# Router weights as TensorE products, second-norm transposes in the first strips, and patches transposed in 64-row tiles

## The chip, the cores and the metric

The kernel runs on one core of a Trainium2 chip. The metric is the device time of one execution in microseconds (us). A core has TensorE (PE in the profile; PEld is its weight load), VectorE (DVE), ScalarE (ACT), GpSimd (POOL) and SyncE (SP), which issues most DMAs. TensorE reads on-chip memory (SBUF) and writes its results to PSUM, which has eight banks of 512 f32 per partition; GpSimd doesn't touch PSUM. Engines run their own instruction streams in order and wait for each other by semaphores.

## What is computed

Eight images of 64 channels by 64 by 64 pass a tower with one block. An involution makes 3x3 taps for every pixel out of the image and applies them; the result is 4096 tokens of 64 features per image, with a class token ahead. Then retention (attention without softmax, with a decay) and a routed feed-forward stage are added to the tokens, each behind a layer norm. The router takes the 2047 tokens of the largest weight:

```python
h = tok_involution(x)                                # taps = conv2(relu(bn(conv1 x))); 3x3 patches * taps
h = concat([cls_tok, h])
h = h + retention(layernorm(h))
x2 = layernorm(h)
weights = x2 @ wr + br                               # one number per token
_, idx = top_k(weights, k); sel = idx[:, :k - 1]     # k = 2048
y = (gelu(x2[sel] @ w1 + b1) @ w2 + b2) * weights[sel]
h = h + (x2 with y put in place of zero at sel)
```

All numbers are f32.

## The kernel before

Images go in four pairs; the two images of a pair lie in the two halves of the 128 partitions (channels) or side by side in the free dimension (tokens). Each engine has a routine per stage, and `walk` calls them in one order: first (pair 0's involution and first norm), then for each pair retention, the involution of the next pair, and the feed-forward stage of this pair; the last pair has only retention and feed-forward. PE, DVE, ACT and POOL meet by counting semaphores (`s_...`).

**Involution.** The image is cut into 13 strips (`NG`) of five rows. For a strip PE transposes patches of the image (L1256: four transposes of 128 x 126, one for each block of 16 columns, both images at once, into bank `pv` or `pt` by turns), ACT copies them to `patch` (L631), PE makes the taps (L1266), DVE masks them (L805), PE applies them to the patches (L1286), and ACT copies the strip out (L643), one strip behind. In strips 0 to 2 of the looped pairs (pairs 1 to 3) PE also makes the rest of the first convolution (L1213), which ACT takes through relu (L617).

**Second norm of the pair before, in the same strips.** Tokens are normed in quarters: sums on DVE (L768, L775), centring and scaling on POOL and DVE (L477, L486, L788), squares on ACT (L656), the root as a power on POOL (L482). POOL multiplies the normed tokens by the router's weights, spread over the partitions in `wr_b` (L493, `router_product`), DVE adds up the features (L1045, `router_sum`, in strips 1, 2, 4 and 7), and POOL adds tokens and normed tokens to `base` (L501). In strips 5 to 12 PE transposes the normed tokens in eight *fills* of four chunks of 128 tokens (L1233), each read by ACT into `xT` (L672); `xT` is what the feed-forward stage multiplies.

**The router.** A weight becomes two 16-bit keys (`router_keys`, L1060 to L1068). The 2047th largest is found digit by digit: DVE asks how many keys reach each threshold (`ask_digit`: L1092 compares, L1095 adds up), PE adds the counts over the partitions (L1221, `count`), DVE takes the digit (L1102, L1104) and sets the next thresholds (L1083). There are 14 questions (`NREQ`). Digits have three bits, the last two of each half two. Question 0 is asked in strip `FIRST_ASKING`, one further question in each later strip, and PE's count of it stands one strip behind; the rest goes on in the feed-forward stage, mixed on DVE with the first norm of the next pair. There `router_select` turns the answers into the selected weights `wsel`.

**Feed-forward.** For each of 16 pieces (`NQ`) PE makes the hidden values (L1437), ACT takes them through gelu (L705), PE makes the output (L1469, behind a bias product, L1460), ACT reads it (L719), DVE weighs it and adds the base (L1035, L1040). From piece 8 on PE also transposes the next pair's first norm (fills of L1233 into `pv`). Counts of the router stand between the pieces by `NEARLY`, `TWICE` and `LATE`. In the last pair fills 0 to 3 of the second norm stand ahead of the first piece, the other four at pieces 1, 2, 5 and 6, and the router's questions start at piece 4.

The table of that order before:

```python
SUM_STRIPS = (1, 2, 4, 7)
FIRST_ASKING = NG - 5
TWICE, LATE = 9, 4
LATE_FILLS = {1: 4, 2: 5, 5: 6, 6: 7}
NEARLY = 5
```

## Time and profile before

| | |
|---|---|
| three runs | 684.56, 688.64, 689.47 us; median 688.64 |
| the profiled execution | 685.93 us |
| its span, first to last instruction | 684.1 us |
| PE busy | 565.2 us, 83% of the span |
| PE weight loads | 443.5 us, 65% |
| DVE busy | 513.6 us, 75% |
| ACT busy | 341.1 us, 50% |
| POOL busy | 361.6 us, 53% |
| mean granted clock of TensorE | 0.933 of full speed |

The span lies inside the profiled execution; the 1.8 us around it belong to the start and the end of the program. Busy times are sums over engines that run beside each other, so none of them is the time by itself: what counts is which wait ends last in each stage. The granted clock has two levels, 1.2 and 2.4 GHz; a mean between them says for what part of a stretch either was granted. In the order of time the rows give the start, the duration, engine, line, operation, tiles written and read, shapes and count; a bracket at the end is the idle time before and what ended it. Matmuls overlap, so the distance of two starts, not the duration, is what a group takes.

### The profile page before, as it was taken

The numbers are of one execution on the slowest core, as the hardware profiler recorded it, in microseconds if no ns is written. First come the engines' busy times: TensorE is split into PE (matmuls) and PEld (weight loads), VectorE is DVE, ScalarE is ACT, GpSimd is POOL, SyncE is SP. The second block draws the span as 40 slices with busy tenths as digits, with TensorE's granted clock in tenths as the row PEclk, the third lists the DMA queues.
The fourth block names the chain that finished last, engine by engine and source line by source line (L and its number), as shares of the span: only waits on it lengthen the run. The fifth ranks groups of instructions, "written<-read, shape, count | busy, mean of one in ns | idle before, by whom it ended". The sixth has DMA issues, their size and how long they took to land. (4 is left out here: it accounts for less than half of the span.)

```text
span 684.1 us, 21481 instructions
## 1 busy us (share of the span) xinstructions
PE 565.2 (83%) x8664; PEld 443.5 (65%) x8664; DVE 513.6 (75%) x1179; ACT 341.1 (50%) x652; POOL 361.6 (53%) x255
## 2 busy tenths in 40 slices
PE   3894289999887989999887989899887989874686
PEld 2483168767765768767766768757765777653565
DVE  1145948977788878966888879966898789867666
ACT  3752323447556734457466724466556632342334
POOL 0000834789516735799327545899138346889000
PEclk9997559999999999999999999999999999987779
DMA  6226010101161421001160511001160410000005
GB/s 201 118 80 155 6 61 3 63 4 38 51 139 24 128 60 66 3 2 49 50 151 22 137 33 64 2 3 59 59 132 3 94 33 3 2 2 1 1 2 124
DMA packets 77669, 38.09 MB, mean 56 GB/s; under 512 B 69382, under 2 KB 76166, under 8 KB 76294
## 3 DMA queue, kind: packets, MB, share of 16 engines
q1 hardware_dynamic: 77314, 36.02, 20.0%
q8 instruction: 70, 1.15, 0.7%
q10 hardware_dynamic: 260, 0.72, 0.3%
q14 instruction: 25, 0.20, 0.1%
HBM read 19.95 MB, written 16.78 MB: 54 GB/s over the span
## 5 line engine op out<-in xcount | busy, mean ns | idle before, releaser
L482 POOL TENSOR_TENSOR st<-st,half 128x16 f32<-128x16 f32 x32 | 96.3, 3011 | 17.9 <-DVE st L777 17.5
L509 POOL TENSOR_TENSOR qk<-terms 128x256 f32<-128x256 f32 x64 | 46.8, 732 | 107.9 <-DVE terms L960 107.9
L705 ACT ACTIVATE terms<-ps,b1t 128x512 f32<-128x512 f32 x128 | 80.7, 683 | 36.7 <-PE ps L1437 36.7
L662 ACT ACTIVATE V<-pa 128x256 f32<-128x256 f32 x61 | 23.5, 385 | 131.7 <-DVE terms L960 114.8
L477 POOL TENSOR_TENSOR xn<-X,st 128x1024 f32<-128x1024 f32 x23 | 43.8, 1904 | 80.9 <-DVE st L770 80.8
L805 DVE TENSOR_TENSOR taps<-ps,cst 126x320 f32<-126x320 f32 (+1 forms) x104 | 45.6, 479 | 48.4 <-PE ps L1266 48.2
L1437 PE MATMUL ps<-xT,w1t 64*128 64x256 f32 x512 | 80.1, 436 | 0.0
L1469 PE MATMUL pa<-w2t,terms 128*64 128x64 f32 x2048 | 76.9, 230 | 0.0
L1303 PE MATMUL pa<-wproj,xT 64*128 64x192 f32 x488 | 58.4, 358 | 19.4 <-ACT V L662 17.6
L1469 PEld LDWEIGHTS pa<-w2t,terms 128*64 128x64 f32 x2048 | 74.1, 146 | 0.0
L958 DVE TENSOR_TENSOR terms<-pa,cos_t 128x512 f32<-128x512 f32 x61 | 42.1, 691 | 22.7 <-PE pa L1303 21.1
L1303 PEld LDWEIGHTS pa<-wproj,xT 64*128 64x128 f32 x488 | 40.5, 192 | 25.2 <-issue 22.9
L486 POOL TENSOR_TENSOR xn<-xn,st 128x1024 f32<-128x1024 f32 x27 | 53.8, 1992 | 1.5
L1437 PEld LDWEIGHTS ps<-xT,w1t 64*128 64x128 f32 x512 | 48.6, 205 | 8.9 <-ACT xT L672 0.3
L998 DVE TENSOR_TENSOR scores<-ps,cst 128x512 f32<-128x512 f32 x64 | 43.6, 681 | 7.9 <-PE ps L1314 7.9
L510 POOL TENSOR_TENSOR qk<-terms 128x256 f32<-128x256 f32 x64 | 48.0, 751 | 0.0
L617 ACT ACTIVATE y<-pa,bn 128x160 f32<-128x160 f32 (+1 forms) x96 | 43.1, 570 | 8.7 <-PE pa L1213 8.2
L1266 PE MATMUL ps<-y,gen_w 64*126 64x128 f32 (+3 forms) x624 | 45.7, 279 | 0.5 <-DVE taps L805 0.5
L1324 PE MATMUL pt<-cst,qk 128*128 128x128 f32 x256 | 42.9, 291 | 3.1 <-POOL qk L510 2.9
L1266 PEld LDWEIGHTS ps<-y,gen_w 64*126 64x126 f32 (+1 forms) x624 | 38.6, 186 | 9.5 <-issue 9.5
L719 ACT ACTIVATE yraw<-pa 128x256 f32<-128x256 f32 x64 | 24.6, 385 | 36.8 <-PE pa L1469 27.2
L1357 PE MATMUL ps<-V,scores 128*64 128x64 f32 x1024 | 41.2, 223 | 0.0
(178 smaller groups left out, 1245.8 us busy)
## 6 DMA issues: line engine op xcount, KB each, us to landing
X<-h_scratch SPq DMA_DIRECT2D x32, 256.0 KB, 4.7
out_dram<-yraw SPq DMA_DIRECT2D x32, 256.0 KB
h_scratch<-strip SPq DMA_DIRECT2D x48, 160.0 KB, 1.8
sq<-in_x_dram SPq DMA_DIRECT2D x7, 1024.0 KB, 5.0
yraw<-in_x_dram SPq DMA_DIRECT2D x1, 1024.0 KB, 7.4
cos_t<-in_position_tables_dram SPq DMA_DIRECT2D x1, 1024.0 KB, 4.9
sin_t<-in_position_tables_dram SPq DMA_DIRECT2D x1, 1024.0 KB, 7.1
cst<-in_small_constants_dram ACTq DMA_DIRECT2D x1, 695.5 KB
```

What stands on the lines that cost most here:

```text
L477: nc.gpsimd.tensor_tensor(quarter(xn, q), quarter(X, q), each_feature(stat(q, 1)), ALU.subtract).then_inc(s_cent, 1)
L482: nc.gpsimd.tensor_tensor(st[:, q, 4, :], st[:, q, 3, :], half[:, 0:2 * CQ], ALU.pow).then_inc(s_rstd, 1)
L486: nc.gpsimd.tensor_tensor(quarter(xn, q), quarter(xn, q), each_feature(stat(q, 4)), ALU.mult).then_inc(s_norm, 1)
L509: nc.gpsimd.tensor_tensor(o[:, :, 0, :, :], a[:, :, 0, :, :], b[:, :, 0, :, :], ALU.subtract)
L510: nc.gpsimd.tensor_tensor(o[:, :, 1, :, :], a[:, :, 1, :, :], b[:, :, 1, :, :], ALU.add).then_inc(s_qk, 1)
L705: nc.scalar.activation(hid[:, k % 2, h, :, :], ps[:, 2 * (k % 2):2 * (k % 2) + 2, 256 * h:256 * h + 256], ACT.Gelu_apprx_tanh, bias=b1t[:, ...
L805: nc.vector.tensor_tensor(taps[0:K, g % 2, u, 0:nh, :].rearrange("p h (b w) -> p h b w", w=WS), ps[0:K, u, 0:nh * W].rearrange("p (h b w) ...
L998: nc.vector.tensor_tensor(RT[:, t % 2, :, :, :], ps[:, 0:2, 0:256].rearrange("p u (c n) -> p u c n", c=2), const("cmask").unsqueeze(1).uns ...
L1266: last = mm(dst[:, rh:nh:3, :], gen_w[us, rh, 0:K], y3[us, HS * g + rh:HS * g + nh:3, :], start=True, stop=True)
L1303: last = mm(projected(j, t)[:, 2 * u:2 * u + 2, :, c, :], xT[us, 2 * t + c, :], wproj[us, :, :, :], start=True, stop=True)
L1437: last = mm(ps[:, 2 * (k % 2) + u, 256 * h:256 * h + 256], w1t[us, 128 * h:128 * h + 128], xT[us, 2 * k:2 * k + 2, :].rearrange("p c l -> ...
L1469: last = mm(pa[l:l + 64, q % 2, 128 * c + 64 * u:128 * c + 64 * u + 64], hid[:, q % 2, h, u, 128 * c + l:128 * c + l + 64], w2t[:, h, :], ...
```

## The change

Six edits hang together.

1. The router's weights become products on PE (`weigh`): for each chunk of 128 tokens `xT` is the stationary operand and `wr_blk` (128 x 2, the router's weights for either image, zero elsewhere) the moving one. POOL's `router_product` and DVE's `router_sum` go; the weights stand in PSUM, where `router_keys` reads them.
2. The second norm's fills move to strips 0 to 6 (`FILLS_AT`, with the PSUM bank of each), the products to strips 4 to 7 (`WEIGHTS_AT`). Fills 0 to 4 share their banks with the first convolution, so fill, convolution and ACT's copies wait for each other there.
3. `FIRST_ASKING` goes from 8 to 7 and `NEARLY` from 5 to 6: one question more is in the strips.
4. Patches are transposed in eight tiles of 64 rows, one per image and column block, and both banks hold one strip (`p_patch`), so that the transposes of a strip wait for ACT's copy of the strip before, where they waited for that of two strips before.
5. POOL makes its last bases only when the keys are made (`keys_made`), and does the third and fourth roots and scalings one after the other.
6. In the last pair fills 0 to 3 stand among the last retention products, the others at pieces 2, 3 and 4, the products at pieces 0, 3 and 4, and questions start at piece 5. The next pair's variances on DVE stand one question later.

```diff
-        SUM_STRIPS = (1, 2, 4, 7)
-        FIRST_ASKING = NG - 5
-        TWICE, LATE = 9, 4
-        LATE_FILLS = {1: 4, 2: 5, 5: 6, 6: 7}
-        NEARLY = 5
+        FIRST_ASKING = NG - 6
+        FILLS_AT = {0: ((0, 0),), 1: ((1, 1),), 2: ((2, 0),), 3: ((3, 1), (4, 0)), 4: ((5, 1),), 5: ((6, 1),),
+                    6: ((7, 1),)}
+        WEIGHTS_AT = {4: (0, 1, 2, 3, 4), 5: (5,), 6: (6,), 7: (7,)}
+        TWICE, LATE = 9, 5
+        LATE_FILLS = {2: (4,), 3: (5,), 4: (6, 7)}
+        LATE_WEIGHTS = {0: (0, 1, 2, 3), 3: (4,), 4: (5, 6, 7)}
+        NEARLY = NG - FIRST_ASKING
...
@@ GpSimd
-            def router_product(j, q):
-                pool.wait_ge(s_norm, at(j, NORMS, LQ + q + 1))
-                pool.wait_ge(s_ss, at(j, NORMS, LQ + q + 1))
-                nc.gpsimd.tensor_tensor(quarter(yraw, q), quarter(xn, q),
-                                        wr_b[:, :].unsqueeze(1).unsqueeze(1).broadcast_to([128, 2, CQ, D]),
-                                        ALU.mult).then_inc(s_prod, 1)
+            def keys_made(j):
+                pool.wait_ge(s_chain, at(j, NCHAIN, NKEYS))
...
@@ VectorE
-            def router_sum(j, q):
-                dve.wait_ge(s_prod, at(j, LQ, q + 1))
-                nc.vector.tensor_reduce(wt[:, :, 1 + CQ * q:1 + CQ * q + CQ], quarter(yraw, q),
-                                        AX.X, ALU.add).then_inc(s_w, 1)
...
-                dve.wait_ge(s_w, at(j, LQ, LQ))
-                link(j, nc.vector.tensor_scalar(wt[:, :, 1:COLS], wt[:, :, 1:COLS], brt[:, 0:1], None, ALU.add))
+                dve.wait_ge(s_w, at(j, NFILL, NFILL))
+                link(j, nc.vector.tensor_scalar(wt[:, :, 1:COLS], weights(j).rearrange("p c u -> p u c"),
+                                                brt[:, 0:1], None, ALU.add))
...
-                variances = {NEARLY + 5 + q: q for q in range(LQ)}
+                variances = {NREQ - 3: (0,), NREQ - 2: (1,), NREQ - 1: (2, 3)}
...
@@ TensorE
+            def weigh(j, n):
+                pe.wait_ge(s_xte, at(j, 2 * NFILL, NFILL + n + 1))
+                for c in range(4 * n, 4 * n + 4):
+                    last = mm(weights(j)[:, c, :], xT[:, c, :], wr_blk[:, :], start=True, stop=True)
+                last.then_inc(s_w, 1)
...
-                        pe.wait_ge(s_patch, at(j, NG, g - 1))
+                        pe.wait_ge(s_patch, at(j, NG, g))
                         for b in range(WB):
-                            last = nc.tensor.transpose(p_patch[g % 2][0:K, 128 * b:128 * b + 128],
-                                                       xblk[:, b, HS * g:HS * g + nh + 2, :].rearrange("p r s -> p (r s)"),
-                                                       const("ident"))
+                            for u in range(2):
+                                us = slice(64 * u, 64 * u + 64)
+                                last = nc.tensor.transpose(p_patch[0:K, b, u, :],
+                                                           xblk[us, b, HS * g:HS * g + nh + 2, :].rearrange("p r s -> p (r s)"),
+                                                           const("ident")[us, us])
...
                         if looped and CONV_AHEAD + k < NCONV:
+                            pe.wait_ge(s_xte, at(jn, 2 * NFILL, NFILL + k))
                             conv(j, CONV_AHEAD + k)
-                        if looped and k >= NG - NFILL:
-                            fill(jn, 1, k - NG + NFILL, pa[:, 1, :])
+                        if looped and k == min(WEIGHTS_AT):
+                            pe.wait_ge(s_xte, at(jn, 2 * NFILL, NFILL + 5))
+                        for n in WEIGHTS_AT.get(k, ()) if looped else ():
+                            weigh(jn, n)
+                        for n, bank in FILLS_AT.get(k, ()) if looped else ():
+                            fill(jn, 1, n, pa[:, bank, :], ahead=1 if n < 6 else 0, conv=j)
```

How the instructions stand on PE in a looped pair's strips. Before, strip 5 with its fill (L1256 patch transposes, L1266 taps, L1233 the fill, L1286 the applies of strip 4):

```order
L1256 MATMUL pt<-cst,xblk 126x128 x4
L1266 MATMUL ps<-y,gen_w 126x2x64 x4
L1266 MATMUL ps<-y,gen_w 126x64 x2
L1233 MATMUL pa<-cst,xn 128x128 x4
L1286 MATMUL ps<-taps,patch 64x5x16 x8
```

Now strip 4, from the end of strip 3 (two fills and its applies) to the applies behind it (L1258 patch transposes, L1268 taps, L1234 the products, L1226 a fill, L1294 applies; the PSUM tiles are all called banks):

```order
L1226 MATMUL pa<-cst,xn 128x128 x8
L1294 MATMUL banks<-taps,patch 64x5x16 x8
L1258 MATMUL banks<-cst,xblk 126x64 x8
L1268 MATMUL banks<-y,gen_w 126x2x64 x4
L1268 MATMUL banks<-y,gen_w 126x64 x2
L1234 MATMUL pa<-wr_blk,xT 128x2 x20
L1226 MATMUL pa<-cst,xn 128x128 x4
L1294 MATMUL banks<-taps,patch 64x5x16 x8
```

Twenty products stand in strip 4 alone, ahead of the sixth fill; strips 5, 6 and 7 have four each, and no fill stands behind strip 6.

On POOL, the involution of a looped pair before, from the end of retention (L477 centring, L486 scaling, L493 router products, L482 roots, L501 bases):

```order
L477 TENSOR_TENSOR xn<-X,st 128x2x8x64
L486 TENSOR_TENSOR xn<-xn,st 128x2x8x64
L493 TENSOR_TENSOR yraw<-xn,wr_b 128x2x512 x2
L482 TENSOR_TENSOR st<-st,half 128x16
L486 TENSOR_TENSOR xn<-xn,st 128x2x8x64
L493 TENSOR_TENSOR yraw<-xn,wr_b 128x2x512
L501 TENSOR_TENSOR base<-X,xn 128x2x512 x2
L482 TENSOR_TENSOR st<-st,half 128x16
L486 TENSOR_TENSOR xn<-xn,st 128x2x8x64
```

And now (L482 centring, L491 scaling, L487 roots, L498 bases):

```order
L482 TENSOR_TENSOR xn<-X,st 128x2x8x64
L491 TENSOR_TENSOR xn<-xn,st 128x2x8x64
L487 TENSOR_TENSOR st<-st,half 128x16
L491 TENSOR_TENSOR xn<-xn,st 128x2x8x64
L487 TENSOR_TENSOR st<-st,half 128x16
L491 TENSOR_TENSOR xn<-xn,st 128x2x8x64
L498 TENSOR_TENSOR base<-X,xn 128x2x512 x4
```

The products are gone, both roots stand ahead of all bases, and the wait for the keys stands between the second and the third base.

On PE, the start of the last pair's feed-forward stage before, from the last retention products (L1357; L1437 hidden values, L1460 bias, L1469 output):

```order
L1357 MATMUL ps<-V,scores 64x64 x8
L1233 MATMUL pa<-cst,xn 128x128 x16
L1437 MATMUL ps<-xT,w1t 128x256 x8
L1233 MATMUL ps<-cst,xn 128x128 x4
L1460 MATMUL pa<-b_split,ones_b 64x256 x2
L1469 MATMUL pa<-w2t,terms 64x64 x16
```

And now, from the last slots of retention on (L1365 retention products, L1322 scores, L1357 the state's part, L1445 hidden values, L1470 bias, L1479 output):

```order
L1226 MATMUL pa<-cst,xn 128x128 x8
L1322 MATMUL banks<-QKT 128x128 x4
L1357 MATMUL banks<-P,QKT 64x64 x8
L1365 MATMUL banks<-V,scores 64x64 x8
L1226 MATMUL pa<-cst,xn 128x128 x8
L1357 MATMUL banks<-P,QKT 64x64 x8
L1365 MATMUL banks<-V,scores 64x64 x8
L1445 MATMUL banks<-xT,w1t 128x256 x4
L1234 MATMUL banks<-wr_blk,xT 128x2 x16
L1445 MATMUL banks<-xT,w1t 128x256 x4
L1470 MATMUL pa<-b_split,ones_b 64x256 x2
L1479 MATMUL pa<-w2t,terms 64x64 x16
```

Sixteen transposes (four fills, two by two) stand ahead of the last two retention slots, and sixteen products behind the first hidden product.

## Rows read from the trace of the kernel before

**Rows 1.** Busy time by stretch: strips of pairs 1 and 2 (columns in the first line).

```profile
core 0: us, PE busy (x) PEld busy (x) DVE busy (x) ACT busy (x) POOL busy (x), PEclk, DMA share, GB/s
156.40:193.20 36.80, 34.93 (x464) 27.23 (x462) 28.91 (x65) 23.83 (x48) 23.89 (x10) 1.00 0.15 50
306.00:344.30 38.30, 36.39 (x464) 28.47 (x462) 29.30 (x65) 23.84 (x48) 23.94 (x10) 0.96 0.14 49
```

**Rows 2.** Order of time, PE, strip 6 of pair 1.

```profile
171.90 0.66 PE L1256 MATMUL ps<-cst,xblk 128*126 128x128 f32 x4
172.48 0.88 PE L1266 MATMUL ps<-y,gen_w 64*126 64x128 f32 x12
173.29 0.66 PE L1233 MATMUL pa<-cst,xn 128*128 128x128 f32 x4
173.88 0.78 PE L1286 MATMUL ps<-taps,patch 126*64 126x80 f32 x16
174.58 0.66 PE L1256 MATMUL pt<-cst,xblk 128*126 128x128 f32 x4
```

**Rows 3.** Order of time, PE, pair 1: the first count, the next pair's first fill.

```profile
183.86 0.20 PE L1221 MATMUL pa<-part,ones_b 128*64 128x14 bf16 x2 [1.87 <-DVE part L1095]
...
220.23 0.92 PE L1233 MATMUL ps<-cst,xn 128*128 128x128 f32 x4
```

**Rows 4.** Order of time, DVE, pair 2: keys, strips with questions, feed-forward steps.

```profile
329.16 1.39 DVE L1060 TENSOR_SCALAR wt<-wt,brt 128x64 f32<-128x64 f32 x1
...
333.36 0.88 DVE L805 TENSOR_TENSOR taps<-ps,cst 126x320 f32<-126x320 f32 x2
...
339.97 0.89 DVE L805 TENSOR_TENSOR taps<-ps,cst 126x320 f32<-126x320 f32 x2
...
342.63 0.75 DVE L805 TENSOR_TENSOR taps<-ps,cst 108x256 f32<-108x256 f32 x2
...
347.34 0.17 DVE L1102 TENSOR_SCALAR pt<-pt 128x6 f32<-128x6 f32 x1 [0.29 <-PE pt L1221]
...
349.82 0.63 DVE L1095 TENSOR_REDUCE part<-qk 128x14 bf16<-128x462 f32 x1
...
360.32 0.17 DVE L1102 TENSOR_SCALAR pt<-pt 128x14 f32<-128x14 f32 x1
...
361.62 1.21 DVE L768 TENSOR_REDUCE st<-X 128x16 f32<-128x1024 f32 x1
```

**Rows 5.** Order of time, POOL, last pair: the four bases.

```profile
622.27 9.26 POOL L501 TENSOR_TENSOR base<-X,xn 128x1024 f32<-128x1024 f32 x4
```

**Rows 6.** Order of time, DVE, last pair: a key, the first question, the last results.

```profile
624.71 2.27 DVE L1063 TENSOR_SCALAR key<-wt 128x66 int32<-128x66 int32 x1
...
633.13 0.63 DVE L1095 TENSOR_REDUCE part<-qk 128x14 bf16<-128x462 f32 x1
...
678.49 0.69 DVE L1035 TENSOR_TENSOR yraw<-yraw,wsel 128x512 f32<-128x512 f32 x1 [1.49 <-ACT yraw L719]
679.22 0.69 DVE L1040 TENSOR_TENSOR yraw<-yraw,base 128x512 f32<-128x512 f32 x1
```

**Rows 7.** Order of time, PE's weight loads, class token: four loads of 128 columns.

```profile
64.78 0.93 PEld L1516 LDWEIGHTS pa<-ccol,w1t 64*128 64x128 f32 x4 [0.46 <-DVE cl L927]
```

**Rows 8.** Busy time by stretch, around those loads; the columns are those of rows 1.

```profile
64.70:65.80 1.10, 1.01 (x6) 1.00 (x6) 0.03 (x1) 0.00 (x0) 0.00 (x0) 0.50 0.85 185
```

**Rows 9.** Order of time, POOL, feed-forward of pair 1: root and scaling of the next pair.

```profile
365.71 2.91 POOL L482 TENSOR_TENSOR st<-st,half 128x16 f32<-128x16 f32 x1 [3.32 <-DVE st L777]
368.70 1.90 POOL L486 TENSOR_TENSOR xn<-xn,st 128x1024 f32<-128x1024 f32 x1
```

**Rows 10.** Order of time, PE, last pair: end of retention, last count, one later piece.

```profile
602.69 0.69 PE L1357 MATMUL ps<-V,scores 128*64 128x64 f32 x16
...
664.72 0.22 PE L1223 MATMUL pt<-tie,tri_b 128*64 128x66 bf16 x2
...
665.40 1.13 PE L1437 MATMUL ps<-xT,w1t 64*128 64x256 f32 x8
...
667.62 1.13 PE L1437 MATMUL ps<-xT,w1t 64*128 64x256 f32 x8
```

More of the change, by code:

```diff
@@ L1187, in ffn @@
                         centre(nx, 0, 3)
-                    if more and n in variances:
-                        ln_var(nx, 0, variances[n])
+                    for q in variances.get(n, ()) if more else ():
+                        ln_var(nx, 0, q)
                 router_select(j)
@@ L1394, in retention @@
                         output(j, k - 3)
+                    if k > NSLOT and is_last(j):
+                        for n in (2 * (k - NSLOT) - 2, 2 * (k - NSLOT) - 1):
+                            fill(j, 1, n, pa[:, n % 2, :], ahead=1)
                     if k == NSLOT + 1:
@@ L1420, in ffn @@
                     pe.wait_ge(s_patch, at(nx, NG, NG))
-                if not more:
-                    for n in range(NFILL // 2):
-                        fill(j, 1, n, pa[:, n % 2, :], ahead=1)
                 asked = NEARLY - 1 if more else 0
@@ L1443, in ffn @@
                         fill(nx, 0, k - NQ + NFILL, pv[:, :])
[L1444 to L1445 removed]
+                    for n in () if more else LATE_FILLS.get(k, ()):
+                        fill(j, 1, n, pv[:, :])
+                    for n in () if more else LATE_WEIGHTS.get(k, ()):
+                        weigh(j, n)
                     if k < NQ and (more or k >= LATE) and asked < NREQ:
```

79 lines of the change are left out of this document (35 added, 44 removed).

## Prediction

> **What bounds the kernel now.** I read the table of stretches first, then the order of time on TensorE (PE), then VectorE (DVE), ScalarE (ACT) and GpSimd (POOL) beside it. Four pairs of images pass; the strips of pairs 1 to 3 (the looped ones) carry the second norm's transposes and the router of the pair before. There PE is full: 34.93 of 36.80 us, clock 1.00 [rows 1]. A strip is four sections with nothing between them [rows 2]: patch transposes 0.58 us, tap products 0.81, a fill (four transposes of tokens) 0.59, the apply products 0.70. The one hole is 1.87 us in strip 9, where PE waits for the router's first question [rows 3]. So PE work added to a strip before that question is paid in full, and work taken off POOL or DVE there is worth nothing by itself.
>
> From that question on, DVE carries a chain: each strip it masks taps and makes one step of the router, 2.66 us from 339.97 to 342.63, of which the step is some 1.8 beside the masks' 0.89 [rows 4]. In the feed-forward stage the chain goes on, mixed with the next pair's first norm, and PE waits for it until the next pair's first fill at 220.23 [rows 3]. After that fill PE is full again. A looped pair is thus measured from its strip 0 (156.4) to that fill: 63.8 us.
>
> The last pair has no strips to hide in. There the chain of router products (POOL), sums, keys and 14 questions (DVE) sets the end: POOL works on its bases from 622.27 to 631.5 [rows 5], and beside it one key operation of DVE takes 2.27 [rows 6], where in a looped pair five of them and a question take 2.8 together [rows 4]. The first question is out only at 633.76 (633.13 + 0.63), the last result is ready at 679.91 [rows 6], and 4 us of store follow.
>
> **The change, part by part.** *Patches.* Four transposes of 128 rows become eight of 64 rows. Eight at the pace of the tap products, whose halves also alternate (12 in 0.81) [rows 2], are 0.54; side by side with half the columns they would be 0.29. The tap products behind them now have the same tile shape, so a change of shape goes as well; I take 0.50, nearest the 0.54, and keep 0.29 and 0.60. 13 strips save 1.0 us in the first involution, where PE is bound too. The single buffer makes strip g's transposes wait for ACT's copy of strip g-1. That copy runs beside the tap products, and these and the applies, 1.5 us of PE work, stand between; queued behind the wait are tap products and with them the masks, so if ACT came late the strip would slip. The close place is strips 0 to 2, where ACT has relus, a square and now the fills' copies; I count 0.2 for all of it, an estimate, and add it nowhere.
>
> *Router weights on PE.* Gone are POOL's products and DVE's sums, hidden in the looped pairs (no PE wait but the 1.87 falls near them). New are 32 products a pair; f32 products show as two matmuls in the trace, so 64, each loading 128 columns of weights to stream two. The trace has nothing like it at full clock. Nearest: four loads of 128 columns with one column streamed, 0.93 us [rows 7], at 0.50, the 1.2 GHz level [rows 8]; 0.235 each, 0.117 at full clock. Bounds: 0.067 (a tap product, halves beside each other) and 0.147 (a fill's transpose) [rows 2]. I take 0.117: 7.5 us a pair, between 4.3 and 9.4.
>
> The Trainium skill ("TensorE: Matmul & The Clock Gate", "LDWEIGHTS (loading the stationary operand)") says that a load's time goes by its columns alone, columns over 1.2 in ns. By it 64 loads are 6.8 us, and the forecast would be some 3 us less.
>
> *A looped pair.* Before, PE had done its work ahead of the first count at 181.99 (183.86 less the wait of 1.87) [rows 3], 25.6 us after strip 0. Until the weights are complete in strip 7 it has, against that, two strips less of transposes, tap products and applies (-2 x 1.39 and -2 x 0.70), 0.08 less in eight strips (-0.6), three more fills (+1.8, the transposes that stood in later strips) and the products (+7.5): 30.0. Behind the weights come six key steps and the first question. Before: 330.55 (the end of the 329.16 row, where POOL's bases stretched the first) to 333.36, 2.8 us [rows 4]; with a short first, 3.1. POOL's wait keeps its last two bases away; behind it in its queue is only the next norm, which waits for loads anyway. So the first question stands at 33.1, where it stood at 27.4 (183.86 - 156.4) [rows 3]. Asking a strip earlier in the order is asking 5.7 us later.
>
> After it the strips hold no fills: PE needs 0.50 + 0.81 + 0.70 and a count, 2.1, but DVE still 2.66. DVE is the bound, PE waits 0.6 a strip. Three steps of 2.66, one of 2.1 (two bits: masks and 1.30, 360.32 to 361.62 [rows 4]) and the last two applies 1.4: 11.4 until the first hidden product, at 44.5. Before it was 36.8 [rows 1].
>
> The feed-forward stage starts one question further: from the first hidden product, one product and a count 1.1; the step with the low halves 3.1 (347.34 to 350.45); two steps of 2.1 with their counts; four sums of 1.3 (the 1.21 row and its mean), a three-bit step 1.8, two of two bits 2.6, a centre and a variance of a sum's size, 2.6 [rows 4]; then POOL's root 2.9 and scaling 1.9 [rows 9]. That is 25.4, and some 0.4 for the last counts: 25.8, before 27.0 (193.2 to 220.2). In it PE waits for the last ordinary count as it does now. The fill comes at 44.5 + 25.8 = 70.3 against 63.8: 6.5 later. Pair 2's strips took 1.5 us more than pair 1's before, at clock 0.96 [rows 1], which I don't add again. Three pairs: 19.5 - 1.5 = +18.0.
>
> *The last pair.* Fills 0 to 3 now stand before the last retention products, so those end 2.1 us after 603.4 (602.69 + 0.69) [rows 10]: 605.5. PE then runs without the old hole: three times hidden and output products (2.22 from 665.40 to 667.62) and two more hidden ones of 1.13 [rows 10], four fills 2.4, the products 7.5, and 1.4 for ACT's copy of fill 6 (an estimate), as fills 6 and 7 share a bank: 20.2, weights at 625.7. Keys and question, with POOL held back until the keys are there: 3.1, so 628.8, 5.0 before 633.76. From the first question to the last count it took 31.0 (633.76 to 664.72) [rows 6, 10] with two fills in between and PE partly at its low level; I take 28. After the last count it took 15.2 to the last result (679.91), with a wait of 1.49 for the last copy out of PE's bank [rows 6]. As counting starts one step later, one hidden product less is left behind the last count, and PE is no longer late: 13.7. End of results 670.5 for 679.9: -9.4.
>
> Sum: -1.0 + 18.0 - 9.4 = +7.6; bounds kept: products -3.2 to +1.9 a pair and in the tail, patches -1.7 to +0.8 by strip 7. Against the profiled execution's own 685.93 us (span 684.1 and 1.8 around it) that is 693.5. The three runs go from 684.56 to 689.47, median 688.64, 2.7 above the profiled one. I leave the forecast at 693.
>
> **The rivals.** *Cheap loads.* If the array loads the products' weights at the tap products' 0.067, weights come 3.2 earlier in each looped pair and in the tail: 693 - 12.8 = 680. For it: tap products do load 126 columns at that pace. Against: there halves alternate, and the cold loads [rows 7], all in one half, don't.
>
> *Patches at half price.* The Trainium skill ("TensorEngine Tiling (Array Packing)", "Theoretical Speedup") gives up to twice the speed for 64-row tiles. As a mechanism of this kernel: eight transposes in 0.29 save another 0.21 a strip, 2.7 in the first involution and 1.7 before each looped pair's weights, but nothing after them, where DVE is the bound: 693 - 7.8 = 685. Against it: loads stay at 126 columns.
>
> *The clock falls in the products.* In strip 4, forty loads in a row stream two columns each, for 4.7 us. Pair 2's strips had the same wait as pair 1's and granted 0.96 [rows 1], so a small hole suffices at times. At the 1.2 GHz level the burst costs up to 4.7 more, and the slow stretch behind a hole cost 1.5; 1.5 to 6.2 a pair, half-way 3.8. Three pairs and 1.6 in the tail: 693 + 13 = 706. It decides if the clock of strips 4 to 5 is under 0.9.
>
> *The tail decides.* If the looped pairs' extra PE time were hidden, as when PE had slack that its modelled ends cover, only the tail and the first involution are left: 685.9 - 10.4 = 675.5. Against it: back-to-back starts [rows 2].
>
> **How the numbers follow.** Forecast 0.38, clock 0.22, cheap loads 0.18, half-price patches 0.12, tail decides 0.10. A measurement of this kernel tells about 1% (6.9 us) from no change, so that faster is below 679 and slower above 693 in terms of the profiled execution, or 682 and 695.5 by the median; the forecast lies near the upper edge, and I split its chance: 0.19 same, 0.18 slower, 0.01 faster. Clock: 0.21 slower, 0.01 same. Cheap loads: 0.10 faster, 0.08 same. Patches: 0.10 same, 0.02 faster. Tail decides: 0.09 faster, 0.01 same. Sums 0.22 faster, 0.39 same, 0.39 slower. The range of 8 in 10 goes from 676, between the tail case and cheap loads, to 706, the clock case. The forecast's own range is 688 to 698.
>
> **What would show it.** In the new profile: products at 0.117 a matmul and 4.7 in strip 4; patch transposes near 0.50 a strip; the first question 33 us after strip 0, then DVE without holes and PE with 0.6 us waits in strips 8 to 12; 70 us from strip 0 to the next pair's first fill; key steps of 0.2 in the last pair, and its results over some 10 us earlier, counted from its retention. The forecast is wrong if the looped stretch stays under 67 us, or if PE doesn't wait in strips 8 to 12.

## The result and the profile after

The changed kernel takes 709.43 us (median of four, 707.84 to 711.25) where the kernel before takes 686.6 beside it: ratio 1.0315, 95% interval 1.0276 to 1.0355. It is slower, by more than the forecast of 693 said, and just outside the range that ended at 706. The page of its profile, first lines:

```profile
span 706.0 us, 22365 instructions
## 1 busy us (share of the span) xinstructions
PE 590.3 (84%) x9128; PEld 476.1 (67%) x9128; DVE 486.3 (69%) x1165; ACT 337.9 (48%) x652; POOL 322.8 (46%) x239
```

DVE and POOL lost 27 and 39 us of work, as the change meant them to, and PE gained 25. The span is 21.9 longer than the 684.1 of before. Where they went, from the orders of time of the two profiled executions (a looped pair from its strip 0 to the next pair's first fill, as in the prediction):

| stretch | before | after | predicted change | measured change |
|---|---|---|---|---|
| start to pair 1's strip 0 | 156.4 | 155.8 | -1.0 | -0.7 |
| pair 1 | 63.8 | 75.8 | | +12.0 |
| pair 2 | 65.4 | 74.5 | | +9.1 |
| pair 3 | 64.0 | 73.9 | | +10.0 |
| three pairs | 193.2 | 224.3 | +18.0 | +31.1 |
| last looped fill to the end | 163.1 | 154.7 | -9.4 | -8.4 |

The miss is in the looped pairs. The table of stretches, columns as in rows 1: first the three looped pairs from strip 0 to the first hidden product, which answer to [rows 1], then strips 4 and 5 of pair 2 cut where the clock falls, then the piece of the feed-forward stage behind count 6.

```profile
155.76:202.81 47.05, 42.67 (x582) 36.93 (x581) 24.31 (x65) 22.87 (x48) 18.95 (x8) 0.89 0.12 40
317.18:362.73 45.55, 41.17 (x581) 35.73 (x580) 24.30 (x65) 22.83 (x48) 18.95 (x8) 0.93 0.12 41
477.33:522.83 45.50, 41.14 (x581) 35.64 (x580) 24.33 (x65) 22.83 (x48) 18.95 (x8) 0.92 0.12 42
...
330.60:333.50 2.90, 2.90 (x28) 2.90 (x27) 0.89 (x2) 0.03 (x1) 2.90 (x2) 1.00 0.19 62
333.50:340.30 6.80, 6.80 (x54) 6.30 (x55) 0.00 (x0) 1.63 (x3) 2.94 (x2) 0.50 0.02 6
...
367.20:370.70 3.50, 3.43 (x44) 3.01 (x44) 1.83 (x6) 0.39 (x1) 0.00 (x0) 0.57 1.30 235
```

The stretch that took 36.8 to 38.3 us takes 45.5 to 47.1, and the granted clock in it is 0.89 to 0.93. The two rows in the middle show where that comes from in pair 2: PE works at 1.00 without a gap (2.90 of 2.90) on strip 4's products, then without a gap at 0.50, the 1.2 GHz level, for 6.8 us. The order of time on PE there and on to the next pair's first fill, pair 2; it answers to [rows 2, 3]. L1258 are patch transposes, L1268 taps, L1234 products, L1226 fills, L1294 applies, L1211 counts, L1445 hidden values:

```profile
330.58 6.03 PE L1234 MATMUL pa<-wr_blk,xT 128*128 128x2 f32 x40
336.47 1.09 PE L1226 MATMUL pa<-cst,xn 128*128 128x128 f32 x4
337.50 1.34 PE L1294 MATMUL banks<-taps,patch 126*64 126x80 f32 x16
338.76 0.69 PE L1258 MATMUL banks<-cst,xblk 64*126 64x64 f32 x8
339.25 1.37 PE L1268 MATMUL banks<-y,gen_w 64*126 64x128 f32 x12
...
342.02 0.77 PE L1294 MATMUL banks<-taps,patch 126*64 126x80 f32 x16
342.73 0.46 PE L1258 MATMUL banks<-cst,xblk 64*126 64x64 f32 x8
343.03 0.82 PE L1268 MATMUL banks<-y,gen_w 64*126 64x128 f32 x12
...
351.35 0.20 PE L1211 MATMUL pa<-part,ones_b 128*64 128x14 bf16 x2 [1.53 <-DVE part L1087]
...
354.00 0.20 PE L1211 MATMUL pa<-part,ones_b 128*64 128x14 bf16 x2 [0.72 <-DVE part L1087]
...
362.73 1.13 PE L1445 MATMUL banks<-xT,w1t 64*128 64x256 f32 x8
...
367.27 0.20 PE L1211 MATMUL banks<-part,ones_b 128*64 128x14 bf16 x2 [2.22 <-DVE part L1087]
...
386.59 0.19 PE L1211 MATMUL banks<-part,ones_b 128*64 128x2 bf16 x2 [2.12 <-DVE part L1114]
...
391.71 0.55 PE L1226 MATMUL banks<-cst,xn 128*128 128x128 f32 x3
```

Strip 4's products take 5.89 us, from 330.58 to 336.47. Behind them every section is slow: the applies 1.26 us from start to start (337.50 to 338.76), the patch transposes 0.49; some 4 us later, at full clock, the same two take 0.71 and 0.30. The first count stands at 351.35, 34.2 us after strip 0 (317.18), the first hidden product at 45.5, the next pair's fill at 74.5. In pair 1 the low stretch was 10.2 us long, the first count at 35.7.

Keys on DVE, first in pair 2, then in the last pair, and the last result; they answer to [rows 4, 6]:

```profile
348.11 0.28 DVE L1050 TENSOR_SCALAR wt<-pa,brt 128x64 f32<-128x64 f32 x1
...
350.66 0.63 DVE L1087 TENSOR_REDUCE part<-qk 128x14 bf16<-128x462 f32 x1
...
657.03 0.28 DVE L1050 TENSOR_SCALAR wt<-banks,brt 128x64 f32<-128x64 f32 x1 [11.84 <-PE banks L1234]
657.35 0.20 DVE L1054 TENSOR_SCALAR key<-wt 128x66 int32<-128x66 int32 x1
...
701.05 0.69 DVE L1035 TENSOR_TENSOR yraw<-yraw,base 128x512 f32<-128x512 f32 x1
```

The slow key of before (2.27 us beside POOL's bases) takes 0.20, and the first question is out 3.2 us after the weights, as in the looped pair. That part of the change did what it says.

### The profile page after: what moved, and what is told of

It reads as the page before. It is cut to its first block, busy times and chain, and to the rows that moved or that the text cites. A ratio compares the mean times of both kernels' runs of the same rounds, so it can differ in the third digit from the quotient of the medians.

```text
span 706.0 us, 22365 instructions
## 1 busy us (share of the span) xinstructions
PE 590.3 (84%) x9128; PEld 476.1 (67%) x9128; DVE 486.3 (69%) x1165; ACT 337.9 (48%) x652; POOL 322.8 (46%) x239
## 4 chain that ended last, share of the span: by engine, by line
PE 52%; DVE 27%; issue 10%; POOL 5%; ACT 4%; DMA 1%; DVEq 0%; SPq 0%; POOLq 0%; ACTq 0%
PE banks L1445 7%; PE pa L1479 6%; PE pa L1311 5%; DVE st L765 4%; PE pa L1203 4%; PE banks L1294 4%; PE pa L1234 4%; PE banks L1268 4%; DVE qk L1084 3%; POOL st L487 3%; PE banks L1226 3%; PE banks L1365 2%; DVE terms L956 2%; PE pa L1226 2%; PE banks L1322 2%
## 5 line engine op out<-in xcount | busy, mean ns | idle before, releaser
L487 POOL TENSOR_TENSOR st<-st,half 128x16 f32<-128x16 f32 x32 | 96.2, 3010 | 44.6 <-DVE st L774 44.6
L802 DVE TENSOR_TENSOR taps<-banks,cst 126x320 f32<-126x320 f32 (+1 forms) x104 | 45.6, 480 | 88.7 <-PE banks L1268 88.7
L702 ACT ACTIVATE terms<-banks,b1t 128x512 f32<-128x512 f32 x128 | 80.7, 684 | 40.1 <-PE banks L1445 40.1
L1445 PE MATMUL banks<-xT,w1t 64*128 64x256 f32 x512 | 80.7, 438 | 0.6 <-issue 0.6
L1479 PE MATMUL pa<-w2t,terms 128*64 128x64 f32 x2048 | 78.2, 233 | 0.0
L482 POOL TENSOR_TENSOR xn<-X,st 128x1024 f32<-128x1024 f32 x23 | 43.8, 1903 | 72.3 <-DVE st L767 72.2
L1479 PEld LDWEIGHTS pa<-w2t,terms 128*64 128x64 f32 x2048 | 75.3, 148 | 0.0
L498 POOL TENSOR_TENSOR base<-X,xn 128x1024 f32<-128x1024 f32 x16 | 37.3, 2351 | 55.9 <-DVE hi L1059 55.9
L1311 PEld LDWEIGHTS pa<-wproj,xT 64*128 64x128 f32 x488 | 40.0, 190 | 25.8 <-issue 23.7
L1445 PEld LDWEIGHTS banks<-xT,w1t 64*128 64x128 f32 x512 | 48.6, 204 | 9.1 <-issue 0.7
L491 POOL TENSOR_TENSOR xn<-xn,st 128x1024 f32<-128x1024 f32 x27 | 53.4, 1978 | 1.5
L995 DVE TENSOR_TENSOR scores<-banks,cst 128x512 f32<-128x512 f32 x64 | 43.7, 682 | 8.9 <-PE banks L1322 8.9
L1268 PE MATMUL banks<-y,gen_w 64*126 64x128 f32 (+3 forms) x624 | 46.7, 286 | 0.6 <-DVE taps L802 0.6
L641 ACT ACTIVATE strip<-banks 128x320 f32<-128x320 f32 (+1 forms) x52 | 22.6, 435 | 49.1 <-PE banks L1294 48.1
L1332 PE MATMUL banks<-cst,qk 128*128 128x128 f32 x256 | 42.5, 289 | 3.1 <-POOL qk L511 2.9
L1268 PEld LDWEIGHTS banks<-y,gen_w 64*126 64x126 f32 (+1 forms) x624 | 42.3, 201 | 1.2 <-issue 0.7
```

Source lines behind the costliest of these rows:

```text
L482: nc.gpsimd.tensor_tensor(quarter(xn, q), quarter(X, q), each_feature(stat(q, 1)), ALU.subtract).then_inc(s_cent, 1)
L487: nc.gpsimd.tensor_tensor(st[:, q, 4, :], st[:, q, 3, :], half[:, 0:2 * CQ], ALU.pow).then_inc(s_rstd, 1)
L491: nc.gpsimd.tensor_tensor(quarter(xn, q), quarter(xn, q), each_feature(stat(q, 4)), ALU.mult).then_inc(s_norm, 1)
L702: nc.scalar.activation(hid[:, k % 2, h, :, :], ps[:, 2 * (k % 2):2 * (k % 2) + 2, 256 * h:256 * h + 256], ACT.Gelu_apprx_tanh, bias=b1t[:, ...
L802: nc.vector.tensor_tensor(taps[0:K, g % 2, u, 0:nh, :].rearrange("p h (b w) -> p h b w", w=WS), ps[0:K, u, 0:nh * W].rearrange("p (h b w) ...
L995: nc.vector.tensor_tensor(RT[:, t % 2, :, :, :], ps[:, 0:2, 0:256].rearrange("p u (c n) -> p u c n", c=2), const("cmask").unsqueeze(1).uns ...
```

## The experiments

My first reading was that the products let the clock fall, that this costs some 3 us a looped pair, and that a second fall behind count 6 costs 1.5 more. The rivals: the products' own time on PE is all there is, or the looped pair is set by DVE's questions whatever PE does.

### What the products cost: a quarter of them

```diff
-                for c in range(4 * n, 4 * n + 4):
-                    last = mm(weights(j)[:, c, :], xT[:, c, :], wr_blk[:, :], start=True, stop=True)
+                last = mm(weights(j)[:, 4 * n:4 * n + 4, :], xT[:, 4 * n, :],
+                          wr_blk[:, :].unsqueeze(1).broadcast_to([128, 4, 2]), start=True, stop=True)
```

> A quarter of the products: each group of four chunks makes its weights with one product of eight columns in place of four of two, so 16 matmuls a pair are left of 64 (the weights of three chunks in four are then copies of the first's, all the rest of the work stays). Theory clock: the burst of 40 loads in strip 4 lets the granted clock fall to 1.2 GHz for 7 to 10 us, so with the burst goes the fall: weights complete at 22 to 24 us after strip 0 (30.8 to 32.4 now), each of three pairs 8 to 9 us shorter and the tail 3: about 682 us, granted clock 1.0 in strips 4 to 6. Rival work alone: 48 matmuls of 0.125 us a pair go and nothing else, 6 us a pair and 3 in the tail: about 688 us, and the clock in strips 4 to 6 still falls. Rival questions: the pair is set by VectorE's questions and by the FFN's waits, the products hide: above 703 us.

Measured: 679.98 us, ratio to before 0.9895 (0.9857 to 0.9934). Weights complete at 22.4 us after strip 0 in all three pairs; the pairs take 67.0, 64.4 and 67.0, together 25.9 less than in the changed kernel. The stretch from 16.3 us after strip 0 of pair 2 on, the place of the changed kernel's 6.8 us at 0.50:

```profile
325.20:332.00 6.80, 6.80 (x116) 5.97 (x116) 2.80 (x7) 3.76 (x8) 2.99 (x2) 1.00 0.22 75
```

It holds at 1.00. 48 products fewer a pair, at the 0.114 us that a later run shows for one at full clock, are 16.4 us for three pairs; the other 9.5 are more than the work. So neither the products' work alone nor the questions alone explain the loss.

### Is it the burst, the loads or the columns?

*Sixteen times the columns:* the stationary operand, so the load, is the same, and the moving one is padded with zeros; each chunk's product is overwritten from its third column on by the next chunk's.

```diff
-        wr_blk = sb("wr_blk", [128, 2])
+        wr_blk = sb("wr_blk", [128, 32])
...
-                    last = mm(weights(j)[:, c, :], xT[:, c, :], wr_blk[:, :], start=True, stop=True)
+                    last = mm(router_bank(j, 0)[:, 128 + 2 * c:160 + 2 * c], xT[:, c, :], wr_blk[:, :],
+                              start=True, stop=True)
```

> The same 64 products a pair with the same loads, but each streams 32 columns (30 of them zeros, overwritten by the next chunk's) in place of two. Theory clock by streamed columns: the product still takes 0.125 to 0.14 us, because its load sets the time, and the granted clock in strips 4 to 6 holds at 1.0: 2.5 to 4 us a pair gained, 698 to 702 us. Rival clock by loads: it falls all the same: 709 us, or 712 with the longer stream. Rival: the columns add time, 0.16 us a product, 6 us more a pair's worth over the three pairs: 715 us.

Measured: 710.81 us, ratio 1.0351 (1.0305 to 1.0398). Strip 4 of pair 2, on PE:

```profile
332.37 6.09 PE L1234 MATMUL pa<-wr_blk,xT 128*128 128x32 f32 x40
338.28 1.09 PE L1226 MATMUL pa<-cst,xn 128*128 128x128 f32 x4
```

5.91 us where it was 5.89: the columns cost nothing, and the clock falls again (mean to the first hidden product 0.83, 0.93 and 0.93). By this run the columns looked innocent.

*Spread out:* a place for the looped pairs' weights outside the banks that the fills use, so that products can stand in strips 1 to 7. (PE's waits for that place move with it and are left out here.)

```diff
-            return router_bank(j, 0)[:, 128:128 + 2 * CH].rearrange("p (c u) -> p c u", u=2)
+            bank = router_bank(j, 0)[:, 128:128 + 2 * CH] if is_last(j) else pt[:, 256:256 + 2 * CH]
+            return bank.rearrange("p (c u) -> p c u", u=2)
...
-        WEIGHTS_AT = {4: (0, 1, 2, 3, 4), 5: (5,), 6: (6,), 7: (7,)}
+        WEIGHTS_AT = {1: (0,), 2: (1,), 3: (2,), 4: (3, 4), 5: (5,), 6: (6,), 7: (7,)}
...
```

> The changed kernel with the same 64 products a pair, spread: the looped pairs' weights get a place of their own in the second half of the patch bank, so that one group of four chunks is made in each of strips 1 to 3, two in strip 4, one in each of strips 5 to 7, in place of five at once in strip 4. Theory clock: no stretch of over 2.1 us of products is left, the granted clock in strips 4 to 6 holds at 1.0, first question 2.5 to 4 us sooner after strip 0 (31.5 in place of 34.1 to 35.7): 698 to 702 us. Rival work alone: the same work of TensorE stands before the first question, whatever the clock: 707 to 711 us. Rival: the waits for ScalarE's reading of the patch bank, new in front of each group, cost 0.3 us a strip: 714 us.

Measured: 711.34 us, ratio 1.0353 (1.0307 to 1.0398). The three looped pairs, strip 0 to the first hidden product:

```profile
155.69:199.02 43.33, 38.53 (x582) 32.74 (x581) 24.26 (x65) 23.32 (x48) 18.96 (x8) 1.00 0.13 44
313.56:359.79 46.23, 41.49 (x582) 35.54 (x581) 24.27 (x65) 23.44 (x48) 18.97 (x8) 0.93 0.12 41
474.10:520.28 46.18, 41.46 (x582) 35.50 (x581) 24.30 (x65) 23.42 (x48) 18.97 (x8) 0.93 0.12 41
```

The same program with the clock held in one pair and not in the others: 2.9 us apart. So the fall costs what I thought, and spreading doesn't prevent it. *Evenly over strips 4 to 7:*

```diff
-        WEIGHTS_AT = {4: (0, 1, 2, 3, 4), 5: (5,), 6: (6,), 7: (7,)}
+        WEIGHTS_AT = {4: (0, 1), 5: (2, 3), 6: (4, 5), 7: (6, 7)}
```

> The changed kernel with the products of two groups in each of strips 4 to 7 (2.0 us a strip) in place of five, one, one, one; nothing else is moved. Theory clock by the burst: the fall goes or shortens to 3.4 us: 699 to 705 us. Rival clock by the sum of the loads over strips 4 to 7, which is the same: the fall stays, a strip later, and with it the time: 707 to 712 us.

Measured: 721.16 us, ratio 1.0496 (1.0436 to 1.0556); the clock from strip 0 to the first hidden product was 0.83, 0.89 and 0.89, lower than in the changed kernel. So the burst in one strip is not what the fall needs: it comes as well when the products are spread.

*As many columns as a transpose of tokens streams:* the edit of the 32 columns, with 128.

> The changed kernel with the same products and loads, but each streams 128 columns (126 of them zeros, overwritten by the next chunk's), as many as a token transpose does. With 32 columns nothing had changed, neither the 5.9 us of strip 4's 40 products nor the low clock. Theory loads: the granted clock falls with the number of products however many columns they stream, so strips 4 to 6 are low again, and the longer stream costs up to 0.02 us a product: 710 to 715 us. Rival columns: with as many columns streamed as loaded the clock holds at 1.0 as it does through the transposes, first question at 31 to 32.5 us after strip 0: 700 to 705 us.

Measured: 696.68 us, ratio 1.0136 (1.0089 to 1.0183). The looped pairs, then strip 4 of pair 2 on PE:

```profile
154.46:197.09 42.63, 38.27 (x582) 32.96 (x581) 24.30 (x65) 22.74 (x48) 18.95 (x8) 1.00 0.13 44
311.66:354.29 42.63, 38.27 (x582) 32.96 (x581) 24.30 (x65) 22.74 (x48) 18.95 (x8) 1.00 0.13 44
468.76:511.39 42.63, 38.25 (x582) 32.94 (x581) 24.29 (x65) 22.73 (x48) 18.95 (x8) 1.00 0.13 45
```

```profile
325.05 4.73 PE L1234 MATMUL pa<-wr_blk,xT 128*128 128x128 f32 x40
329.62 0.60 PE L1226 MATMUL pa<-cst,xn 128*128 128x128 f32 x4
```

The clock holds in all three pairs, whose stretches now agree to 0.01 us. Forty products take 4.57 us, 0.114 each, with 64 times the columns. The first count stands at 31.25 us after strip 0 in each pair, so the falls had cost 4.4, 2.9 and 2.9: 10.2 us of the looped pairs. It isn't one lucky execution: with 128 columns the clock held up to the first hidden product in all six profiled pairs (three here, three in the last run of the feed-forward stage below); with 64 products of 2 or 32 columns it fell there in 17 of 18 (the changed kernel and the runs with 32 columns, spread, even, with 128-row patches and with five questions). The theory of the loads falls; that of the columns stands, though nothing moved at 32.

### What the patches cost

*The 64-row transposes alone, on the kernel before:*

```diff
-                        pe.wait_ge(s_patch, at(j, NG, g - 1))
+                        pe.wait_ge(s_patch, at(j, NG, g))
                         for b in range(WB):
-                            last = nc.tensor.transpose(p_patch[g % 2][0:K, 128 * b:128 * b + 128],
+                            for u in range(2):
+                                us = slice(64 * u, 64 * u + 64)
+                                last = nc.tensor.transpose(p_patch[0:K, b, u, :],
...
```

> The kernel before with the 64-row patch transposes alone. Theory: eight 64-row transposes take 0.30 to 0.40 us a strip where four of 128 rows took 0.58; strips 0 to 7 of the three looped pairs are TensorE's, so 8 x 0.28 x 3 = 6.7 us go, the first involution loses as much clock as it gains: about 680 us (ratio 0.99). Rival: strips of the looped pairs wait for VectorE or ScalarE instead, or for the single patch bank: 685 to 688 us, ratio 1.00.

Measured: 686.78 us, ratio 0.9997 (0.9968 to 1.0026). The transposes do take 0.30 (322.56 to 322.86 below), and the time goes into a wait of 1.00: pair 2, on PE.

```profile
318.30 0.78 PE L1287 MATMUL banks<-taps,patch 126*64 126x80 f32 x16
319.01 0.46 PE L1257 MATMUL banks<-cst,xblk 64*126 64x64 f32 x8
320.46 0.88 PE L1267 MATMUL banks<-y,gen_w 64*126 64x128 f32 x12 [1.00 <-DVE taps L804]
...
322.56 0.46 PE L1257 MATMUL banks<-cst,xblk 64*126 64x64 f32 x8
322.86 0.82 PE L1267 MATMUL banks<-y,gen_w 64*126 64x128 f32 x12
```

DVE's masks, behind a variance and the sums of the router's products, are the next to end. *Undone in the changed kernel* (the same diff the other way):

> The changed kernel with the patches transposed in 128-row tiles again, into two banks in turn. Theory: TensorE bounds strips 0 to 7 of the changed kernel, so there the transposes' 0.55 us in place of 0.30 show in full, 8 x 0.25 x 3 = 6 us, 714 to 717 us, though alone on the kernel before they won nothing, since its strips waited for VectorE. Rival: they are hidden here too: 708 to 711 us.

Measured: 726.4 us, ratio 1.0589 (1.0515 to 1.0664), over what I expected. In pair 1, with a low stretch of 6.8 us as in pairs 2 and 3 of the changed kernel, the weights come at 33.2 us after strip 0 against 30.9 and 30.8 there: 2.3 a pair, where 2.0 had been worked out. The rest goes with the clock: in pair 2 the low stretch is 30.7 us long, and the mean to the first hidden product is 0.73. So the 64-row patches are worth 2.3 us a looped pair in a kernel whose PE bounds those strips, and nothing in the one before. Why the stretch became so long is open.

### What the feed-forward stage costs

The changed kernel's stage, from the first hidden product to the next fill, took 28.8, 29.0 and 28.4 us where I had 25.8. PE waits 2.2 us at count 6 and falls to 1.2 GHz behind it.

*Outputs in the other bank first:*

```diff
-                    if k == 1 and more:
+                    if k == 2 and more:
                         pe.wait_ge(s_cmp, at(j, NREQ, NEARLY + 1))
...
-                                        last = mm(pa[l:l + 64, q % 2, 128 * c + 64 * u:128 * c + 64 * u + 64],
+                                        last = mm(pa[l:l + 64, (q + 1) % 2, 128 * c + 64 * u:128 * c + 64 * u + 64],
```

> The changed kernel with the FFN's outputs in the other of their two banks first, so that output 0 doesn't wait until VectorE has left the counts' bank with question 6; output 1 does. Theory: the wait of 2.2 us at the FFN's count 6 and the low clock behind it (3.4 us long) cost 2 to 3 us a looped pair, because the six questions asked in the strips put the turn from the high to the low digits there: first hidden product to next fill 26 to 27 in place of 28.4 to 29.0, 701 to 704 us. Rival: VectorE's chain of questions and variances ends the FFN whatever stands before it, so the wait returns at the end: 708 to 711 us.

Measured: 709.82 us, ratio 1.0326 (1.0279 to 1.0374): nothing. The run told little, because count 6 itself, which waits for the same question, stands ahead of output 0 in PE's queue; I had looked at the bank and not at the queue.

*Five questions in the strips:*

```diff
-        FIRST_ASKING = NG - 6
+        FIRST_ASKING = NG - 5
```

> The changed kernel with five questions in the strips in place of six: keys and first question with strip 8, the turn from the high to the low digits later in the FFN. In the run with swapped banks the count of question 6 still stood ahead of output 0 in TensorE's queue, so that run didn't take the wait away; this one moves the turn. Theory: the wait of 2.2 us at count 6 goes, and the low clock behind it: first hidden product to next fill 27.0 to 27.5 in place of 28.4 to 29.0, first hidden product at 45 to 46 as now: 1.5 to 2 us a looped pair, 703 to 706 us. Rival: ten questions in place of nine are left to the FFN, so its end waits longer: 708 to 712 us.

Measured: 731.5 us, ratio 1.0629 (1.0579 to 1.0679). The wait of 2.2 us went, but the stage took 31.8, 31.2 and 31.2 us, and the first count came 5.8 us behind the weights in place of 3.3. In this kernel six are better than five. But the run doesn't price the sixth question by itself: the next pair's sums and variances hang on fixed questions (from 8 and from 11 on), and so stand one question later beside five questions than in the kernel before, which also has five, with a stage of 27.0 to 27.2. How much of the longer stage is theirs is open.

*The wait filled with work:* on the kernel of 128 columns, two matmuls ahead of count 6 whose result nobody reads.

```diff
+                    if more and k == 1:
+                        for _ in range(2):
+                            mm(pv[:, :], const("ident"), cst[:, 0:512], start=True, stop=True)
```

> The run named wide128 with two matmuls of 128x512 (the identity with a stretch of the constants, into the bank of the token transposes, which nothing reads then) put in front of count 6 in the FFN of the looped pairs, where TensorE waits 2.2 us for VectorE. Theory: that wait lets the granted clock fall 0.1 us behind it for 3.4 us, which makes the FFN 28.8 to 29.0 us long; the runs quarter (one pair) and t128 (three pairs) had the same wait without the fall and 26.9 to 27.4 us. Filled, the fall doesn't come: 27.2 to 27.5 us, 1.5 us a pair, 691 to 693 us. Rival: the fall comes all the same or at the next wait: 696 to 698 us.

Measured: 696.44 us (689.74 to 698.4, ten runs), ratio 1.0112 (1.008 to 1.0143). The profiled execution, one of 690.73, shows no low stretch there and stages of 26.6, 27.7 and 27.2 us; but only two of the ten executions were so short, the others took 694.76 to 698.4, as without the filling, and were not profiled. So the median doesn't bear the theory out: that filling the wait keeps the clock up is not shown. What the fall costs, one program under two clocks shows. Rows of the run with a quarter of the products, pair 2, count 6, and the table of stretches behind it:

```profile
350.92 0.20 PE L1211 MATMUL banks<-part,ones_b 128*64 128x14 bf16 x2 [2.21 <-DVE part L1087]
```

```profile
350.90:354.30 3.40, 3.38 (x80) 2.94 (x80) 2.52 (x9) 1.32 (x3) 0.00 (x0) 1.00 0.91 188
```

The same wait, 2.21, without a fall: that stage took 26.9 us, those of its pairs 1 and 3, with the fall, 28.5 and 28.4. The three stages of the run with 128-row patches, with the wait and without the fall, took 27.2 to 27.4. So the wait alone doesn't decide whether the clock falls. Where the fall enters DVE's chain, two steps behind count 6 stand side by side, first pair 2 of the changed kernel, then (second fence) pair 2 with a quarter of the products:

```profile
371.43 0.18 DVE L1094 TENSOR_SCALAR banks<-banks 128x14 f32<-128x14 f32 x1 [1.96 <-PE banks L1211]
```

```profile
353.49 0.18 DVE L1094 TENSOR_SCALAR banks<-banks 128x14 f32<-128x14 f32 x1 [0.38 <-PE banks L1211]
```

DVE waits 1.96 us for PE in place of 0.38, and the step starts 8.7 us after the first hidden product in place of 7.1: 1.6 us.

### Each pair as it does best

*Looped pairs as before, last pair as changed, 64-row patches.* The edits of the last pair are those of the change; in the looped pairs products, sums and fills stay as they were.

```diff
+                        if more:
+                            act.wait_ge(s_w, at(j, LQ, LQ))
...
-                dve.wait_ge(s_w, at(j, LQ, LQ))
-                link(j, nc.vector.tensor_scalar(wt[:, :, 1:COLS], wt[:, :, 1:COLS], brt[:, 0:1], None, ALU.add))
+                dve.wait_ge(s_w, at(j, LQ, NFILL if is_last(j) else LQ))
+                made = weights(j).rearrange("p c u -> p u c") if is_last(j) else wt[:, :, 1:COLS]
+                link(j, nc.vector.tensor_scalar(wt[:, :, 1:COLS], made, brt[:, 0:1], None, ALU.add))
```

> The looped pairs as in the kernel before (weights by GpSimd's products and VectorE's sums, transposes of the second norm in strips 5 to 12), the last pair as in the changed one (products on TensorE, transposes in the last slots of the retention, keys ahead of three of GpSimd's bases), and the 64-row patch transposes. Theory: all that the change lost stands in the looped pairs and all that it won in the last one, 8.4 us from the last looped FFN to the end: loops of 64 to 66 us, 676 to 680 us, ratio 0.988. Rival: the last pair's gain is bought by the loops (it starts with other waits, or at another clock): 684 to 688 us.

Measured: 679.87 us, ratio 0.992 (0.988 to 0.996). Looped pairs of 64.2, 64.8 and 64.9 us; last looped fill to the end 157.1, so 6.0 won there of the 8.4. *The same with 128 columns in the last pair's products:*

> The run named hybrid (looped pairs as before, last pair as changed, 64-row patches) with the last pair's products streaming 128 columns in place of two. Theory: in the hybrid's tail the granted clock fell for 6.8 us in the 32 products behind the first hidden product and for 6.8 us in the 24 of the last groups; streamed wide they hold it, as in the looped pairs of the run wide128, which is worth 2 to 3 us each, less 0.3 where VectorE's questions take it up: 674 to 677 us, ratio 0.982 to 0.987. Rival: the tail waits for ScalarE's reads and VectorE's norm between the groups, so that the same 6.8 us come back as waits: 679 to 681 us.

Measured: 675.79 us, ratio 0.9826 (0.9797 to 0.9854), the fastest of all. From the first hidden product to the first count, first without the wide columns, then (second fence) with them:

```profile
605.10:632.90 27.80, 26.41 (x264) 22.12 (x264) 8.04 (x16) 10.87 (x19) 9.60 (x5) 0.76 0.01 1
```

```profile
603.40:626.70 23.30, 20.85 (x266) 17.59 (x266) 8.04 (x16) 11.79 (x21) 8.93 (x4) 1.00 0.01 2
```

4.5 us shorter at clock 1.00 in place of 0.76. The same stretch took 23.2 us in the two other profiled runs with 128 columns and 24.5 in the changed kernel with two, so how much the columns win here differs. From the last looped fill to the end it takes 154.6, 8.6 less than before.

## Why the prediction was wrong, step by step

The direction of each part was right: the looped pairs lost, the last pair won, the patches gave little. The sum was some 14 us short, 13.1 of them in the looped pairs.

*Weights complete at 30.0 us after strip 0, first question at 33.1: the step that failed.* It added PE's work at full clock. At full clock it would even have been early: 31.25 in the run with 128 columns, because patches cost 0.30 and not the 0.50 that I took (1.6 us in eight strips), while the products' 0.117 was right (0.114). In fact it came at 35.7, 34.2 and 34.1, as the products streaming two columns let the clock fall to 0.50 for 10.2, 6.8 and 6.8 us. That was the rival *the clock falls in the products*, at 0.22: its price of 1.5 to 6.2 a pair, 3.8 half-way, measured 4.4, 2.9 and 2.9; its condition, a clock under 0.9 in strips 4 to 5, was met (0.50 for 6.8 to 10.2 us from strip 4 on); its 706 was near, partly by luck, as the cheaper strips and the longer stage below, neither of them in its sum, nearly cancel. With the clock held by 128 columns the three pairs still took 214.5 us, 21.3 more than before: two thirds of the 31.1 stay without these falls. What I had in hand for it I used the wrong way: the nearest loads of before stood at the 1.2 GHz level [rows 7, 8], and I halved their time to full speed instead of asking which level the products would have.

*From the first question to the first hidden product 11.4:* 11.4 measured, with PE waiting 0.72 a strip for DVE (predicted 0.6). Right.

*The feed-forward stage 25.8: the second step that failed.* It took 28.4 to 29.0, 8.8 us over three pairs. Some 1.5 a pair is the second fall, behind count 6, by the stages that had the wait and not the fall (26.9 to 27.4). The other 1.1 to 1.6 sit in no single term. In pair 2 of the run with a quarter of the products, without the fall, it was 4.5 us from the first hidden product to count 6 (predicted 4.2, with PE's wait of 2.21 inside it), 4.4 to the first sum (4.2), 12.4 from there to the end of the variance (12.2) and 5.5 to the fill (5.2). I had taken one question out of the stage and 1.2 us with it; without the fall the stage takes about what it took before, 27.0 to 27.2.

*Sum of the looped pairs:* +10.2 for the first falls, -5.6 for the cheaper strips (33.1 less 31.25, three times), +8.8 for the stage: 13.4, where they missed by 13.1; the 0.3 lie in the forecast's account of the pairs before, 192.9 us for three where they took 193.2.

*Patches:* -1.0 in the first involution; measured -0.7 to pair 1's strip 0. At 0.30 a strip it should have been more; a low stretch of 6.8 us (29.8 to 36.6, clock 0.50) stood in the first strips, which the kernel before didn't have. That the 0.7 comes from the patches is not shown: the run with 128-row patches reached that strip at 154.4, sooner than the 155.8 with 64-row ones.

*The last pair -9.4:* -8.4. Weights came 21.8 us after the last retention product (predicted 20.2; the clock was 0.88 from the first hidden product to the first count, and that stretch, 24.5 us, took 23.2 in the runs with 128 columns), the first question 3.2 behind them (3.1), the last count 27.9 behind the first question (28), the last result 13.6 behind that (13.7). The run of looped pairs as before with this tail shows that the gain needs nothing of the looped pairs' edits.

*Cheap loads* and *patches at half price*: the first was wrong, 0.114 us a product and not 0.067; the second was true of the transposes (0.30) and didn't bring its 685, since the clock took more. *The tail decides* was wrong: the looped pairs' extra work showed in full.

## What to carry to other kernels

Work moved to the engine that bounds a stage is paid in full there, however idle it makes the others; the same change that lost 31 us in the looped pairs won 8 in the last one, where nothing hid the work that it replaced, so ask stage by stage and keep both forms. When an edit adds many matmuls that stream few columns, look at the granted clock of that stretch before trusting a sum at full clock; streaming zero columns up to the width of the load cost nothing here (0.114 us a product) and won back 10 us in the looped pairs. A duration scaled from a row at the other clock level is an estimate that already assumes the answer.

## What the runs showed of the hardware that I had not expected

- PE without a gap fell to 1.2 GHz in products of 128 loaded and 2 streamed columns, and in the same with 32; with 128 streamed columns it held 2.4 GHz in all three pairs. The Trainium skill ("TensorE: Matmul & The Clock Gate", "What's actually happening") ties the clock to how busy the engine has lately been. The row behind the wait of 2.22 us at count 6 agrees (0.57 in 3.50 us), though the same wait also passed without a fall. In the products the rows show something else: the clock fell with PE busy 2.90 of the 2.90 us before.
- The time of a product didn't depend on its streamed columns: 40 took 5.89 us with 2 and 5.91 with 32, both partly at the low clock, and 4.57 with 128 at the high one; the last pair's 32 products with 2 columns, at the high one too (636.83 to 640.50 in the changed kernel), took 3.67, 0.115 each. The Trainium skill ("TensorE: Matmul & The Clock Gate", "LDWEIGHTS (loading the stationary operand)") gives a load's time by its columns, by which an estimate for 128 is 0.107 us; the 0.114 of the run with 128 columns is near it.
- Eight 64-row transposes took 0.30 us where four of 128 rows took 0.58.
- A low stretch is not the same from pair to pair: 10.2 and 6.8 us in the changed kernel, none and 6.8 with the products spread, 6.8 to 30.7 with 128-row patches. What sets its length no run here told.
